# Diagonal products in groups of three, three and two chunks, with the late gate halves moved

### What does this kernel compute?

```python
proj = hidden_states @ in_proj_w.T
gate, hBC, dt = jnp.split(proj, [INTER, INTER + CONV_DIM], axis=-1)
...
M = Gm * Lmat                                            # decay times C.B inside a chunk
Y_diag = jnp.einsum('bclsh,bcshp->bclhp', M, X)          # inside the chunk
states = jnp.einsum('bclhn,bclhp->bchpn', B_decay, X)    # what a chunk adds to the state
...
Y_off = jnp.einsum('bclhn,bchpn->bclhp', Cc, prev_states) * sdo[..., None]   # from the old state
y = (Y_diag + Y_off).reshape(b, L, H, P) + D_res
xg = scan_out * jax.nn.silu(gate)
...
return normed @ out_proj_w.T
```

### What was edited?

The decay buffers `m_t` become three. The diagonal products run after chunk 2 (chunks 0, 1, 2), after chunk 5 (3, 4, 5) and after chunk 7 (6, 7), on TensorE and on VectorE. Late gate half 5 moves from behind chunk 2 to behind chunk 3, so that the five stand after chunks 0, 1, 3, 4 and 6. ScalarE's exponential of chunk c waits for the diagonal product of chunk c - 3 instead of c - 2.

```diff
-        m_t = [sb(f"m_t{s}", [P, 2, UC], F32) for s in range(2)]
+        m_t = [sb(f"m_t{s}", [P, 2, UC], F32) for s in range(3)]
...
-        FOLLOW = {0: 3, 1: 4, 2: 5, 4: 6, 6: 7}
+        FOLLOW = {0: 3, 1: 4, 3: 5, 4: 6, 6: 7}
+        DIAGONAL = {2: (0, 1, 2), 5: (3, 4, 5), 7: (6, 7)}
...
                 def exp_sums(J, q, c):
-                    wait(act, s_yd, done8(J, q, max(c - 1, 0)))
+                    wait(act, s_yd, done8(J, q, max(c - 2, 0)))
                     act.wait_ge(s_dabs, done8(J, q, c) + 1)
-                    act.activation(m_t[c % 2][:, :, :], D.rearrange("p (r n) -> p r n", r=2), ACT.Exp,
+                    act.activation(m_t[c % 3][:, :, :], D.rearrange("p (r n) -> p r n", r=2), ACT.Exp,
...
-                    v = m_t[c % 2][:, :, :].rearrange("p r (i l) -> p r i l", i=UP)
+                    v = m_t[c % 3][:, :, :].rearrange("p r (i l) -> p r i l", i=UP)
...
-                        if c % 2:
-                            diagonal(c - 1)
-                            diagonal(c)
+                        for d in DIAGONAL.get(c, ()):
+                            diagonal(d)
...
-                                                 m_t[c % 2][:, r, tok(i)], start=True, stop=True)
+                                                 m_t[c % 3][:, r, tok(i)], start=True, stop=True)
...
-                        if c % 2:
-                            diagonal(c - 1)
-                            diagonal(c)
+                        for d in DIAGONAL.get(c, ()):
+                            diagonal(d)
```

### Where does the old version spend its time?

The page is one execution under the profiler, slowest core; times in us unless marked ns, Lnnn a source line. Parts: engine busy times, 40 slices in busy tenths (PEclk is TensorE's granted clock), DMA queues, the critical chain, the costliest instruction groups (busy, mean ns, idle before and its releaser), DMA issues. The chain is left out here.

```text
span 1941.9 us, 30092 instructions
## 1 busy us (share of the span) xinstructions
PE 1865.7 (96%) x10834; PEld 1537.0 (79%) x10834; DVE 1365.8 (70%) x1644; ACT 1099.7 (57%) x1368; POOL 543.8 (28%) x369
## 2 busy tenths in 40 slices
PE   6898999999999999999999999999999999989997
PEld 5677788888888888888888888888878887867886
DVE  7666679677967796779677967796779677973236
ACT  4543576467646764676467646764676467653233
POOL 1250433043304330433043304330433043300002
PEclk9999999999999999999999999999999999989999
DMA  2365534443544353435443544354435343621122
GB/s 94 97 179 154 177 103 153 121 145 101 154 120 146 100 154 121 147 100 153 120 146 102 153 121 147 102 152 120 144 103 153 120 148 100 195 77 44 45 70 82
DMA packets 238529, 240.98 MB, mean 124 GB/s; under 512 B 20609, under 2 KB 178945, under 8 KB 238401
## 3 DMA queue, kind: packets, MB, share of 16 engines
q1 hardware_dynamic: 236016, 235.28, 40.3%
q0 software_dynamic: 2384, 3.94, 0.6%
HBM read 221.33 MB, written 17.83 MB: 123 GB/s over the span
## 5 line engine op out<-in xcount | busy, mean ns | idle before, releaser
L60 PE MATMUL psum<-xT_hi,w_hi 128*128 128x512 f32 x1256 | 518.9, 413 | 29.0 <-DVE w_lo L1063 12.6
L62 PE MATMUL psum<-xT_hi,w_lo 128*128 128x512 f32 x1256 | 493.9, 393 | 0.0
L61 PE MATMUL psum<-xT_lo,w_hi 128*128 128x512 f32 x1256 | 492.3, 392 | 0.0
L1422 POOL TENSOR_TENSOR hsc<-hb,cpar 128x1024 f32<-128x1024 f32 x64 | 137.3, 2145 | 868.1 <-ACT hb L1152 868.1
L1266 DVE SCALAR_TENSOR_TENSOR hb<-psum,cpar,hb 128x1023 f32<-128x1023 f32 x189 | 242.2, 1282 | 133.2 <-ACT hb L1133 128.7
L60 PEld LDWEIGHTS psum<-xT_hi,w_hi 128*128 128x128 f32 x1256 | 237.7, 189 | 96.4 <-DVE hb L1266 13.8
L62 PEld LDWEIGHTS psum<-xT_hi,w_lo 128*128 128x128 f32 x1256 | 237.3, 189 | 52.5
L61 PEld LDWEIGHTS psum<-xT_lo,w_hi 128*128 128x128 f32 x1256 | 238.1, 190 | 46.6
L1235 DVE TENSOR_TENSOR m_t<-m_t,bcg 128x1024 f32<-128x1024 f32 x128 | 171.0, 1336 | 111.8 <-ACT m_t L1091 111.8
L1086 ACT ACTIVATE psum<-psum 128x1024 f32<-128x1024 f32 x128 | 129.5, 1012 | 150.4 <-PE psum L1468 150.4
L68 PE MATMUL psum<-w_hi,g_hi 128*128 128x512 f32 x512 | 205.1, 401 | 3.2 <-DVE g_lo L1326 2.4
(11 more groups left out here) (169 smaller groups left out, 3042.9 us busy)
## 6 DMA issues: line engine op xcount, KB each, us to landing
w_raw<-w_main SPq DMA_DIRECT2D x256, 256.0 KB, 2.7
bcg<-bcg_scratch SPq DMA_DIRECT2D x128, 512.0 KB, 4.0
bcg<-bcg_scratch SPq DMA_DIRECT2D x128, 256.0 KB, 4.5
edec<-ecs_scratch SPq DMA_DIRECT2D x224, 128.0 KB, 4.1
w_raw<-w_ffn SPq DMA_DIRECT2D x22, 256.0 KB, 2.7
w_raw<-w_down SPq DMA_DIRECT2D x22, 256.0 KB, 2.6
w_raw<-w_bcdt SPq DMA_DIRECT2D x17, 256.0 KB, 2.9
bcg_scratch<-hb SPq DMA_DIRECT2D x8, 512.0 KB, 3.4
```

Source lines behind the costliest of these rows:

```text
L60: pe.matmul(out, w_hi[:, w], x_hi[:, kc, cols], start=(kc == 0), stop=False)
L61: pe.matmul(out, w_hi[:, w], x_lo[:, kc, cols], start=False, stop=False)
L62: last = pe.matmul(out, w_lo[:, w], x_hi[:, kc, cols], start=False, stop=(kc == KC - 1))
```

### How long did it take before?

| what | value |
|---|---|
| time, median of 3 runs | 1943.15 us (1942.85 to 1943.3) |
| profiled execution: own time, span | 1943.68 us, 1941.9 us |
| TensorE matmuls busy | 1865.7 us (96%) |
| VectorE, ScalarE, GpSimd busy | 1365.8, 1099.7, 543.8 us (70%, 57%, 28%) |
| granted TensorE clock, mean | 0.994 of full speed |
| L1524 diagonal matmuls | x2048, 125.9 us busy, 276 ns each |
| VectorE's state addition L1298 waited for GpSimd's L1433 | 3.4 us in total, 8 times, longest 0.4 us |

### Faster or slower?

Change in run time: +1.7%.

The changed kernel takes 1977.02 us (1975.09 to 1978.95) against 1943.22 us: ratio 1.0171, 95% interval 1.0159 to 1.0183, 33.8 us slower. The direction was forecast; the size was not, and the time lies outside the range.

What follows compares the result with a forecast made beforehand. The prediction took TensorE, busy 96% of the span, to bound the chunk loop. Its terms, 15 plus 6 minus 3, gave 18 us slower: 1961.5 us, range 1956 to 1967, with chance 0.91 of slower by over 0.2%.

Steps and rivals of the forecast that it cites:

- The state wait: Second half-groups, old-state product of chunk 2: TensorE stands still about 2 us for the state, 8 x 1.9 = 15 us lost.
- The wait inside a triple: In a group of three, the third product needs its bank read first: 0.1 to 0.3 us, 32 triples, 6 us lost.
- The gain of one group less: One of four diagonal groups removed in each of 16 half-groups, 0.2 us each for entering and leaving: 3 us gained.
- The strongest way to the other side: GpSimd delivers the carried product early once VectorE's traffic shifts, no wait arises, only group entries are saved: 1940 us.

### Why was the prediction right in direction and wrong in size?

The change collects the diagonal products of the scan into groups of three, three and two, and moves a late gate half. It made the kernel 33.8 us slower (1943.22 to 1977.02 us). The main cause is that TensorE, the engine that bounds the loop, now meets two waits that the order of before had covered: the third product of each triple (a group of three) waits for VectorE to read one of only two PSUM banks, about 20 us in all, and in second half-groups the old-state product of chunk 2 waits 2.1 us for its state, 16.6 us in all. With a third PSUM bank for these products and GpSimd's sum of squares out of the way of the state, the changed kernel took 1940.76 us, 3.6 us below the kernel before run beside it; with the bank alone it was 17.6 us above, with the sum moved alone 14.8 us above.

Point by point:

- The state wait, forecast at 15 us: right in place and size, in its cause only in part. The forecast said that the state of chunk 2 depends on GpSimd's carried product and not on any diagonal product, so that TensorE would come 1.9 us too early. The state was added 10.60 us after the loop's first matmul, against 10.55 us before, and TensorE waited 16.6 us in 8 places. Moving the sum of squares (3.39 us on GpSimd) behind the carried products left 0.4 us of the wait in each place and took 19.0 us off the time. But VectorE had waited only 0.42 us for the carried product; the sum also ran beside VectorE's weight split, which took 2.90 us, and 1.55 us once the sum was moved. Of the 1.85 us by which the state then came sooner, the split gave 1.35 us; the forecast had only GpSimd's late product. It also said that first half-groups would not wait; they did not.
- The wait inside a triple, forecast at "0.1 to 0.3 us per triple, 32 triples, 6 us": **this is the step that failed.** The mechanism was right, a bank that must be read first and VectorE busy with its state work; the term was mis-sized by a factor of three. Without the wait a triple takes 2.77 us. With it triples took 3.10 and 3.29 us in first half-groups and 3.85 and 3.45 us in seven of the eight second ones, in the eighth 3.00 and 3.44 us, 20.0 us too much in all. The estimate did not follow VectorE's order up to the read. In every triple three instructions of the state, begun about 0.6 us apart at the least, stand before it. Ahead of those, in the group read here, stands after chunk 2 of a second half-group the product with the decay factors (2.08 us beside GpSimd), and after chunk 5 a weight split (0.69 and 0.75 us); after chunk 2 of a first half-group VectorE waits another 0.16 us for TensorE's own addition to the state. A third bank alone made the triple of the same second half-group 2.77 us.
- The gain of one group less, forecast at 3 us: small, as said, and somewhat larger. With the third bank and the sum moved, a first half-group's loop was 0.30 us shorter than before; for 16 half-groups that makes an estimate of 16 x 0.3 = 4.8 us. In second half-groups a remaining stop for the state took most of it back (0.07 us shorter).
- The strongest way to the other side, that GpSimd would deliver the carried product early by itself and the time would be 1940 us: it did not happen by itself; it took the move, and the third bank as well.

The sum with measured terms: 20.0 + 16.7 - 4.8 = 31.9 us of the 33.8, where 16.7 is 8 x 2.09 us, the state stop's growth over the 0.23 us that second half-groups already lost there before. In one second half-group a stretch at half clock cost a further 1.65 us: the triple began 4.03 us after the start of the old-state product there, in the others 2.38 us. That makes about 33.5 us. The 16 chunk loops of the profiles together grew by 32.8 us, so the sum holds to about 1 us.

The Trainium skill, page "SBUF — State Buffer", section "Who interferes with whom", says that a VectorE instruction with two SBUF inputs contends with a GpSimd instruction that reads SBUF. The trace agrees in direction: the product with the decay factors took 2.08 us beside two of GpSimd's products (`carried` and `xdec`), and 1.23 us where GpSimd stood idle.

The Trainium skill, page "Perfetto Trace Analysis", section "Optimizing Tensor Performance", advises rotating independent matmul groups through different PSUM banks so that the reading of one overlaps the next group's matmuls. The third bank bears that out here: 2.77 us for a triple instead of 3.10 to 3.85 us.

What was not tried: the late carried product and the long weight split were not separated, since moving the sum of squares changed both. And the gate half's move and the third decay buffer were not run by themselves. Since removing the two waits brings the kernel below its old time, they can't hold a large share of the loss.

### What carries over to other kernels?

When work on a saturated engine is gathered into a longer run, count its output buffers against the run: with two banks and three products the third waits for the reader, so ask when the reading engine gets there in its own order, not how long one read takes. And before taking work out of the place between a producer and its consumer, look at how much of that work was covering the producer's latency: here 1.9 us of diagonal products hid a state that came no sooner without them. Regrouping paid only after both were mended: the kernel then came 3.6 us below the old one. The moved sum alone made the old kernel 1.6 us faster, with an interval that reaches to no difference, so about 2 us are left for the regrouping.

### What did the runs show of the hardware that was not expected?

After a state wait of about 2.1 us TensorE sometimes went on at the lower of its two clock levels, 1.2 GHz, for about 3 us. In the profile of the kernel with the third bank alone this happened in four of eight second half-groups, in the changed kernel's profile in one. Two stretches of the third-bank kernel, each just behind such a wait, and one of the changed kernel (stretch in us, length, busy time and instructions of each engine, granted clock, DMA share, GB/s):

```profile
488.50:492.00 3.50, 3.50 (x24) 2.60 (x24) 3.48 (x4) 1.01 (x1) 2.20 (x3) 0.56 0.48 154
686.00:689.50 3.50, 3.50 (x53) 3.06 (x53) 3.50 (x5) 2.12 (x2) 2.62 (x3) 1.00 0.63 193
```

```profile
297.00:300.00 3.00, 3.00 (x13) 2.19 (x12) 2.98 (x4) 0.00 (x0) 1.26 (x2) 0.50 0.41 133
```

In the first stretch TensorE got through 24 records where the second has 53, and that group's triple took 3.55 us though no bank was waited for. The waits ahead of both were alike (2.09 and 2.10 us), so the length of the stop does not tell which clock follows; what does was not tried. In this kernel a stop of 2.1 us could thus cost more than its own length: with the third bank alone, the four loops with the lower clock took 1.6 us longer than the other four.
